# One slot less for five sorted tiles in a four-layer sparse graph network

**Profile.** The page is one execution under the profiler, slowest core; times in us unless marked ns, Lnnn a source line. Parts: engine busy times, 40 slices in busy tenths (PEclk is TensorE's granted clock), DMA queues, the critical chain, the costliest instruction groups (busy, mean ns, idle before and its releaser), DMA issues.

```text
span 1360.4 us, 14119 instructions
## 1 busy us (share of the span) xinstructions
PE 674.4 (50%) x3739; PEld 482.4 (35%) x3739; DVE 952.3 (70%) x2690; ACT 678.2 (50%) x1374; POOL 946.7 (70%) x1002
## 2 busy tenths in 40 slices
PE   0000000000000134758888765889888569989963
PEld 0000000000000022446656653566566436667653
DVE  6799869988741431767788884888787836667654
ACT  7534333341030244445766744767667447666741
POOL 1677777777676764777777656777777567777776
PEclk9999999999999999889999987899999779999985
DMA  8988877873148532645544414223233153434221
GB/s 276 336 279 269 282 239 244 282 250 111 42 135 228 114 107 53 238 146 172 177 147 135 140 39 136 84 84 115 84 84 112 42 136 86 116 84 115 53 53 46
DMA packets 101483, 199.57 MB, mean 147 GB/s; under 512 B 18260, under 2 KB 47960, under 8 KB 96792
## 3 DMA queue, kind: packets, MB, share of 16 engines
q1 hardware_dynamic: 68488, 113.26, 24.3%
q0 software_dynamic: 32912, 85.36, 23.6%
HBM read 172.85 MB, written 25.71 MB: 146 GB/s over the span
## 4 chain that ended last, share of the span: by engine, by line
POOL 30%; DVE 22%; issue 17%; PE 11%; DMA 9%; ACT 7%; SPq 2%; POOLq 0%; DVEq 0%; ACTq 0%
POOL adj_groups L663 15%; POOL work L602 8%; DMA work<-table,early_slots 6%; DVE rows L1389 3%; DVE work L1691 3%; PE ps_acc L899 3%; POOL work L642 3%; DVE work L1683 3%; POOL sorted_rows L612 2%; DVE score_s L1667 2%; PE ps_big L872 2%; ACT work L1145 2%; DVE work L1657 2%; POOL out_dram L631 2%; DVE work L1632 2%
## 5 line engine op out<-in xcount | busy, mean ns | idle before, releaser
L663 POOL DMA_INDIRECT adj_groups<-table,rows x516 | 489.7, 949 | 172.5 <-issue 152.1
L602 POOL DMA_INDIRECT work<-table,early_slots x256 | 244.3, 954 | 119.2 <-issue 111.5
L899 PE MATMUL ps_acc<-hs_rows,pT 128*128 128x128 f32 x1728 | 243.0, 286 | 40.9 <-ACT pT L1153 26.4
L899 PEld LDWEIGHTS ps_acc<-hs_rows,pT 128*128 128x128 f32 x1728 | 218.9, 199 | 53.8 <-ACT pT L1153 39.6
L1043 ACT ACTIVATE hT<-adj_groups,minus_half 128x4096 bf16<-128x4096 int32 x32 | 118.7, 3708 | 171.6 <-DMA adj_groups<-in_adj_dram 171.6
L1632 DVE CUSTOM_DVE_ANT_0 work<-ps_big,adj_groups 128x512 f32<-128x512 f32 x216 | 148.1, 686 | 67.2 <-ACT adj_groups L1138 46.1
L1350 DVE FIND_INDEX8 found_at<-ones,adj_groups 128x8 uint32<-128x520 int32 x256 | 176.9, 693 | 0.0
L720 PE MATMUL ps_big<-onehot_b,before_b 128*128 128x400 bf16 x2 | 0.8, 517 | 293.1 <-DVE onehot_b L1420 293.1
L1153 ACT ACTIVATE pT<-ps_big 128x512 f32<-128x512 f32 x216 | 127.7, 591 | 31.9 <-PE ps_big L887 31.6
L887 PEld LDWEIGHTS ps_big<-ident,work 128*128 128x128 f32 x864 | 111.9, 146 | 84.8 <-issue 71.8
L887 PE MATMUL ps_big<-ident,work 128*128 128x128 f32 x864 | 135.3, 281 | 0.0
(11 more groups left out here) (222 smaller groups left out, 1321.1 us busy)
## 6 DMA issues: line engine op xcount, KB each, us to landing
adj_groups<-in_adj_dram SPq DMA_DIRECT2D x32, 2048.0 KB, 9.7
adj_groups<-mask SPq DMA_DIRECT2D x18, 1024.0 KB
mask<-adj_groups SPq DMA_DIRECT2D x9, 1024.0 KB, 4.4
adj_groups<-table,rows POOLq DMA_INDIRECT x516
hs_rows<-table SPq DMA_DIRECT2D x12, 512.0 KB, 6.4
work<-table,early_slots POOLq DMA_INDIRECT x256
rows<-sorted_rows SPq DMA_DIRECT2D x1, 2304.0 KB, 16.0
rows<-in_x_dram SPq DMA_DIRECT2D x4, 512.0 KB, 6.1
```

What stands on the lines that cost most here:

```text
L602: pool.indirect_dma_start(early_rows[:, b, k, :], None, tables[0], bass.IndirectOffsetOnAxis(ap=early_slots[:, b, k:k + 1], axis=0))\
L663: pool.indirect_dma_start(gathered[k % 3][:, s * width:(s + 1) * width], None, tables[layer], bass.IndirectOffsetOnAxis(ap=rows[:, t, s:s ...
L899: mm = pe.matmul(ps_acc[:, 0:D], pT[:, g % 2, b * P:(b + 1) * P], hs[:, j, :], start=(j == 0), stop=(j == T - 1))
```

**Timings so far.**

| what | value |
| --- | --- |
| measured | 1360.84 us (1360.64 to 1361.8) |
| profiled execution | 1362.19 us, its span 1360.4 us |
| GpSimd busy | 946.7 us (70%) |
| VectorE busy | 952.3 us (70%) |
| TensorE busy | 674.4 us (50%) |
| ScalarE busy | 678.2 us (50%) |
| gathers of layers 1 to 3 (L663) | 516, 489.7 us busy |
| gathers of layer 0 after the sort (L642) | 56, 54.8 us busy |

**Computes.**

```python
h = relu(layernorm(x)); x = x + max_over_neighbours(h, adj)            # layer 0
h = relu(layernorm(x)); x = x + attention_mlp(h, adj, Wq, Wk, Wv, ...) # layer 1: softmax(q k^T masked), MLP
h = relu(layernorm(x)); x = x + leaky_attention(h, adj, W, b)          # layer 2: only adj == 1 occurs, head 0
h = relu(layernorm(x)); x = x + gat(h, adj, W, a)                      # layer 3: additive scores, elu
```

**Patch.** The table of slots gets 12 slots instead of 13 for tile 3, 11 instead of 12 for tile 5, 10 instead of 11 for tile 7, 7 instead of 8 for tile 19 and 5 instead of 6 for tile 27. The other tiles keep theirs. The number of runs, and so of checks, is the same; the checks, the gathers, the slot work and the plan follow the table.

```diff
-RUNS = [(0, 23), (1, 15), (2, 13), (4, 12), (6, 11), (8, 10), (10, 9), (16, 8), (20, 7), (24, 6), (28, 5), (30, 4)]
+RUNS = [(0, 23), (1, 15), (2, 13), (3, 12), (5, 11), (7, 10), (10, 9), (16, 8), (19, 7), (24, 6), (27, 5), (30, 4)]
```

**Estimate beforehand.** GpSimd's gathers were taken to bound layer 0 until about 505 us and all of layer 3, a mixed path layers 1 and 2. 2.5 + 1.5 + 1.5 + 2.5 = 8 us off 1360.8 gives 1352.8 us, range 1347 to 1358.

**After the run.** New time over old: 0.9934, so faster.

The kernel after takes 1353.39 us (median of 6 runs, 1352.22 to 1354.72), against 1361.14 us of before in the same runs (1357.69 to 1364.06): a ratio of 0.9934 with a 95% interval of 0.9921 to 0.9947, or 7.75 us less. The profiled execution took 1354.72 us, its span is 1353.0 us.

What follows compares the result with a forecast made beforehand.

Steps and rivals of the forecast that it cites:

- Layer 3, forecast 2.5 us: Last layer, GpSimd from end to end: two fewer gathers at 1.25 us each give 2.5 us.
- Layer 0, forecast 2.5 us: First layer: three fewer gathers before GpSimd waits for ScalarE, worth 3.75 us; 2.5 us counted because later tiles may hold the path.
- Layers 1 and 2, forecast 1.5 us each: Middle layers, mixed path: two fewer slots each, part lost where TensorE's dense tiles decide; 1.5 us counted per layer.
- The GpSimd half: Middle layers: two fewer slots worth about 2.5 us of GpSimd per layer, gathers being only 15% of layer 1's chain.
- VectorE's half: Middle layers: two fewer slots worth about 1.5 us of VectorE per layer; 0.39 us per slot, scores about as much again.
- The plan, for which nothing was counted: Sparse tiles' schedule: late starts come one step earlier, step count stays 98; no gain of its own in the sum.
- the strongest risk: Tile 25 ahead of dense tile 7 and shifted VectorE work stall layers 1 and 2 about 5 us each; about 1365 us; slower 0.06.
- The forecast's 8 us: Whole kernel: 2.5 + 1.5 + 1.5 + 2.5 us over layers 0 to 3, taken from 1360.8 us.

**Why the prediction was right in its total, and where its steps were not.**

The forecast was 1352.8 us and the measured time 1353.39 us. The total came out for reasons that were partly others than those given.

The main cause: the gain has two halves. About 3.8 us are GpSimd's gathers that are no longer issued, three in layer 0 and two in layer 3. About 4 us come in layers 1 and 2, and there not from gathers. In the pair of traces 2.3 us of them lie behind the maximum of the sixth dense row (a dense row is all 4096 columns of one dense tile), where VectorE has less slot work and the plan starts seven sparse tiles one step earlier; 1.6 us lie ahead of it in layer 1, where VectorE and TensorE do the same work and TensorE's clock took another course (granted at 0.50 up to 615 us before, at 1.00 from 611 us on after).

- **Layer 3, forecast 2.5 us for two gathers fewer on a path that is GpSimd's from end to end.** Right in mechanism, a little large: the layer went from 258.6 to 256.6 us, and all traces with the two gathers lie between 258.5 and 258.8, all with the new number of gathers at 256.4 to 256.6. So a gather removed was worth 1.0 us, and with six more gathers the layer grew by 7.1 us, 1.2 us each.
- **Layer 0, forecast 2.5 us of the 3.75 us that three gathers take.** Right in mechanism, too large: 1.8 us. The rest turned into waits for ScalarE's rows, 4.24 us instead of 3.65 ahead of one store and 2.15 us new at an earlier one. With twelve more gathers the layer grew by 12.2 us, 1.0 us each, so a gather added costs more there than one removed gives. In a kernel with this part of the change alone the total stayed at 1360.5 us (ratio 0.9989 to 1.0009), though its layer 0 was 1.4 us shorter; its median is 0.7 us below before's, and the interval, which reaches 1.5 us, does not settle whether the rest was lost.
- **Layers 1 and 2, forecast 1.5 us each from two slots, priced at 1.5 us of VectorE or 2.5 us of GpSimd.** The GpSimd half of this fails: six more gathers per layer left layer 1 at 286.0 us against 286.1, because GpSimd was waiting for buffers and the waits shrank from 9.0 to 2.9 us; in layer 2 they cost 1.4 us, about 0.2 us each. VectorE's half holds in its mechanism, while the price was too high: with three slots more on each of tiles 19 and 27 in layers 1 and 2, VectorE was busy for 3.8 and 3.6 us more, 0.62 us a slot where the forecast had about 0.78. The kernel took 1358.7 us, 5.3 us for 12 slots, so the four slots of the change are worth about 4 x 0.44 = 1.8 us over both layers, an estimate by that rate. The kernel with the new slots on the old plan agrees: 5.9 us less than before, of which 3.8 us are layers 0 and 3, leaves 2.1 us.
- **The plan, for which nothing was counted, and whose new order was named as the strongest risk (5 us lost in each of two layers).** This is the step that failed. With the new plan and the old slots the kernel took 1358.8 us, 2.45 us less than before (ratio 0.9966 to 0.999). The runs of both kernels fall into a slower and a quicker group, by the course of TensorE's clock in before; group against group it is 1.8 to 2.0 us, and behind the sixth dense row of the traces 1.5 us, so it is a gain of about 2 us and not a loss. The step count stayed at 98, but a count of steps is not a time: after the last dense row's maximum, layers 1 and 2 together took 107.1 us before, 106.9 us with the new slots on the old plan, 105.6 us with the new plan alone and 105.4 us after, which fits sparse work that moves out of the tail.
- **The sum.** 3.8 us (gathers in layers 0 and 3), 1.8 us (slot work) and 2.45 us (plan) make 8.05 us against 7.75 us measured; with about 2 us for the plan it is 7.6 us. The forecast's 8 us was 5 for layers 0 and 3, 1.2 too many, and 3 for layers 1 and 2, about 1 too few. That the total came within 0.6 us is luck in so far as these two errors cancelled.

What the sum does not settle is a single kernel: with all nine gathers put back and the rest of the change kept it took 1353.5 us, as if they cost nothing. Its layers 0 and 3 did lose 3.8 us, and its layer 2 was 4.1 us shorter than after's, with TensorE granted 0.87 and 1.00 where after's was at 0.53 and 0.79. That such a course can come without any change to layer 2 is shown by the kernel with tiles 3, 5 and 7 alone, whose layer 2 has the instructions of before and took 267.4 us against 270.8. What decides the course stays open, so that the split of the 4 us in layers 1 and 2 is known to a microsecond or two and not better. Layer 1's 3.4 us in the pair of traces has the same flaw: 1.7 us of it were there at the third dense row, 81.8 and 80.1 us from the layer's start, before any shortened tile. The three traces with the old number of gathers in layer 0 reached the sixth dense row of layer 1 after 158.2 to 158.4 us, the four with three fewer after 156.9 to 157.9 us. That could mean that the end of layer 0 sets the course, but the kernel with twelve more gathers in layer 0 took 157.2 us, so it is not shown.

**What to carry to other kernels.**

A removed transfer was worth most of its issue time only where the issuing engine had no waits in that stage that took up the time; read those waits stage by stage, because a gather added cost 1.2 us in layer 3 and nothing in layer 1. Where a table feeds both the work and the schedule, price the moved schedule as a term of its own, and test it alone by giving work and schedule separate tables. When an effect is as small as the scatter of a stage, make the dose larger: nine gathers put back said nothing in the total, thirty more said where each of them counts. And compare runs group by group where they fall into two: of the 2.45 us that the new plan gave by the medians, about 2 were left.

**What the runs showed of the hardware.**

TensorE's clock in one stage took two courses with the same instructions: over 8 us of layer 2 it was granted at 0.79 or at 1.00, with 26 or 37 matmuls run, and the layer took 270.8 or 267.4 us. Ahead of it lay 4 us at 0.55 in the one case and 0.88 in the other, with TensorE busy for 3.52 and 2.81 us. A third trace, of the kernel with the new slots on the old plan, had 0.60 there with 16 matmuls, and its layer took 272.2 us. In layer 1, both traces show TensorE idle until ScalarE had converted a late mask, 12.36 us before and 10.67 us after; two stretches after that idle time, before:

```profile
609.00:611.00 2.00, 1.90 (x4) 1.16 (x5) 1.03 (x3) 0.70 (x3) 1.39 (x3) 0.50 0.78 309
613.00:615.00 2.00, 2.00 (x9) 1.72 (x9) 0.00 (x0) 0.46 (x3) 1.39 (x3) 0.50 0.51 92
```

and after:

```profile
609.00:611.00 2.00, 2.00 (x11) 1.38 (x10) 1.71 (x7) 0.28 (x1) 1.39 (x3) 0.64 0.92 342
611.00:613.00 2.00, 2.00 (x15) 1.48 (x14) 0.00 (x0) 1.07 (x4) 1.59 (x2) 1.00 0.57 94
```

The clock was at 2.4 GHz from 611 us on in the after trace, and in the trace of before it was still at 1.2 GHz up to 615 us, though TensorE had begun only 1.67 us later (609.10 against 607.43 us). The Trainium skill, TensorE: Matmul & The Clock Gate, What's actually happening, says that the lower clock is the default, that activity releases it, and that the same kernel has a different number of slow matmuls from run to run. These traces agree: the course differed by 3.4 us in one layer with the same instructions, nearly as much as the 3.8 us that layers 0 and 3 gained by the gathers.
